# One VectorE product in two places of a recommendation tower, written as several smaller ones

## The diff under test

`normalize` loops over pairs of features: 7 products of 2 x 64 numbers on each partition for the first half and 6 for the second, in place of one of 14 x 64 and one of 12 x 64. `scale` makes 4 products of 8 samples by 32 numbers in place of one of 32 samples. Reads, writes, strides and results are the same. The waits stand ahead of the first product as before, and the semaphore is raised by the last.

```diff
-                nc.vector.tensor_tensor(nrm[:, :, f0:f0 + n].rearrange("p d n -> p n d"), emb[t % 2][:, f0:f0 + n, :],
-                                        rstd_n[:, f0:f0 + n].unsqueeze(2).broadcast_to([P, n, D]), ALU.mult).then_inc(nrm_ready, 1)
+                for f in range(f0, f0 + n, 2):
+                    last = nc.vector.tensor_tensor(nrm[:, :, f:f + 2].rearrange("p d n -> p n d"), emb[t % 2][:, f:f + 2, :],
+                                                   rstd_n[:, f:f + 2].unsqueeze(2).broadcast_to([P, 2, D]), ALU.mult)
+                last.then_inc(nrm_ready, 1)
...
-                nc.vector.tensor_tensor(V[t % 2][:, :, c, :, :, 0:NP].rearrange("e h m q p -> e h (m q) p"), yb[c % 2][:, :, :, :],
-                                        rstd_y[c % 2][:, :].rearrange("e (h s) -> e h s", h=2).unsqueeze(3).broadcast_to([P, 2, 16, NP]),
-                                        ALU.mult).then_inc(y_scaled, 1)
+                for j2 in range(2):
+                    for m in range(0, 4, 2):
+                        s = 16 * j2 + 4 * m
+                        last = nc.vector.tensor_tensor(V[t % 2][:, j2, c, m:m + 2, :, 0:NP].rearrange("e m q p -> e (m q) p"),
+                                                       yb[c % 2][:, j2, 4 * m:4 * m + 8, :],
+                                                       rstd_y[c % 2][:, s:s + 8].unsqueeze(2).broadcast_to([P, 8, NP]), ALU.mult)
+                last.then_inc(y_scaled, 1)
```

## The computation

```python
y = layer_norm(jnp.einsum('bnd,ed->bne', sparse_t, Ws), gs, bs)   # 26 features a sample
y = jnp.einsum('bne,pn->bep', y, Wsi)                             # mixed into 32
y = layer_norm(y, gsi, bsi)
T = jnp.concatenate([x[:, None, :], jnp.swapaxes(y, 1, 2)], axis=1)
Z = jnp.einsum('bnd,bmd->bnm', T, T)
out = layer_norm(Z[:, TRIL_I, TRIL_J] @ Wl.T, gl, bl)             # then three dense layers
```

## The kernel as it stood

| what | us |
|---|---|
| median of 3 runs (662.34 to 663.91) | 663.4 |
| the profiled execution's own time | 663.65 |
| its span in the profile | 661.8 |
| TensorE matmuls busy | 524.8 (79%) |
| VectorE busy | 507.5 (77%) |
| GpSimd busy | 447.5 (68%) |
| ScalarE busy | 296.7 (45%) |
| the part of the span with gathers being issued | 3.0 to 576.3 |

### Its profile

One profiled execution on the slowest core, in us unless ns is written; L12 is line 12 of the kernel. 1 busy time (PEld: TensorE's weight loads), 2 busy tenths in 40 slices (PEclk: granted clock), 3 DMA queues, 4 the chain that ended last, 5 costly groups with the idle time before them and its releaser, 6 DMA issues.

```text
span 661.8 us, 17224 instructions
## 1 busy us (share of the span) xinstructions
PE 524.8 (79%) x6955; PEld 399.7 (60%) x6955; DVE 507.5 (77%) x705; ACT 296.7 (45%) x730; POOL 447.5 (68%) x422
## 2 busy tenths in 40 slices
PE   1644757966979897998979897979699797997986
PEld 1444545644666665675757575666567575766655
DVE  3597889998796979697978978797959787787500
ACT  0501424463555555364636464554536453645422
POOL 6777777777777777777777777777777777600000
PEclk9999889997989999899989998999989998999999
DMA  8211111111111111111111111111111111100000
GB/s 192 79 21 34 26 25 34 25 33 25 32 27 33 27 36 26 33 26 33 26 25 33 26 34 26 33 26 33 26 33 26 26 24 25 24 2 2 3 1 1
DMA packets 22607, 20.20 MB, mean 31 GB/s; under 512 B 12016, under 2 KB 14720, under 8 KB 22528
## 3 DMA queue, kind: packets, MB, share of 16 engines
q0 software_dynamic: 13312, 13.66, 10.7%
q1 hardware_dynamic: 8400, 4.33, 2.5%
q10 hardware_dynamic: 816, 1.11, 0.5%
HBM read 19.07 MB, written 0.01 MB: 29 GB/s over the span
## 4 chain that ended last, share of the span: by engine, by line
PE 43%; POOL 19%; issue 14%; DVE 10%; DMA 6%; ACT 6%; SPq 2%; ACTq 0%; DVEq 0%; POOLq 0%
POOL emb L255 19%; PE b_l L396 10%; PE b_l L418 8%; PE b_y L342 6%; DMA emb<-in_tbl,idx 5%; PE b_mix L330 4%; PE b_z L354 4%; PE b_a L321 3%; PE b_a L312 3%; ACT mixed L505 2%; SPq L208 2%; ACT sq_o L567 1%; PE b_l L425 1%; DVE byn L786 1%; DVE nrm L777 1%
## 5 line engine op out<-in xcount | busy, mean ns | idle before, releaser
L255 POOL DMA_INDIRECT emb<-in_tbl,idx x416 | 446.8, 1074 | 128.0 <-issue 120.1
L510 ACT ACTIVATE sq<-yb 128x1024 f32<-128x1024 f32 x64 | 67.7, 1058 | 156.6 <-DVE yb L791 156.6
L791 DVE TENSOR_TENSOR yb<-b_y,bias_y 128x1024 f32<-128x1024 f32 x64 | 78.2, 1222 | 38.0 <-PE b_y L342 36.6
L342 PE MATMUL b_y<-mixed,projw 64*128 64x512 f32 x256 | 74.3, 658 | 19.4 <-ACT mixed L505 19.3
L312 PE MATMUL b_a<-ident,emb 128*128 128x128 f32 x208 | 40.3, 313 | 56.9 <-DMA emb<-in_tbl,idx 42.9
L798 DVE TENSOR_REDUCE var_y<-sq 128x32 f32<-128x1024 f32 x64 | 77.8, 1215 | 6.7 <-ACT sq L510 5.6
L806 DVE TENSOR_TENSOR V<-yb,rstd_y 128x1024 f32<-128x1024 f32 x64 | 78.5, 1226 | 2.2
L330 PE MATMUL b_mix<-mix,byn 128*128 128x128 f32 x512 | 77.1, 300 | 0.0
L494 ACT ACTIVATE embt<-b_a 128x512 f32<-128x512 f32 (+1 forms) x64 | 33.0, 515 | 95.5 <-PE b_a L312 95.4
L396 PE MATMUL b_l<-wlt,zt 128*128 128x512 f32 x160 | 72.9, 603 | 0.5 <-ACT zt L561 0.5
L321 PE MATMUL b_a<-gram_w,embt 128*128 128x128 f32 x416 | 68.8, 312 | 5.7 <-ACT embt L494 5.3
(11 more groups left out here) (131 smaller groups left out, 699.1 us busy)
## 6 DMA issues: line engine op xcount, KB each, us to landing
emb<-in_tbl,idx POOLq DMA_INDIRECT x416, 2.5
dense<-in_r_dense_t SPq DMA_DIRECT2D x16, 128.0 KB, 2.2
V<-in_L_rec_Wl ACTq DMA_DIRECT2D x1, 1056.0 KB, 5.2
w<-in_W_top SPq DMA_DIRECT2D x2, 512.0 KB, 6.3
w<-in_W_top SPq DMA_DIRECT2D x1, 768.0 KB, 5.2
out_y<-y_sb SPq DMA_DIRECT2D x16, 0.5 KB
idx<-in_ids SPq DMA_DIRECT2D x1, 195.0 KB
wd<-in_L_rec_Wd SPq DMA_DIRECT2D x1, 128.0 KB
```

The source lines that it names most:

```text
L255: pool.indirect_dma_start(out=emb[t % 2][:, f, :], out_offset=None, in_=tables[f], in_offset=bass.IndirectOffsetOnAxis(ap=idx[:, t, f:f + ...
L342: last = nc.tensor.matmul(b_y[:, j2, :], projw[r, :], mixed[c % 2][r, :], start=True, stop=True, tile_position=(64 * j2, 0))
L510: nc.scalar.activation(sq[:, :, :, :], yb[c % 2][:, :, :, :], ACT.Square, scale=NP ** -0.5).then_inc(y_squared, 1)
L791: nc.vector.tensor_tensor(yb[c % 2][:, :, :, :].rearrange("e h s p -> e (h s) p"), b_y[:, :, :].rearrange("e h (s p) -> e (h s) p", p=NP), ...
```

## Timing with the edit

Run time went down by 5.5%.

The changed kernel takes 628.23 us (median of 9 runs, 623.98 to 629.29) against 663.33 us before; the ratio is 0.9453, 95% interval 0.9425 to 0.9481. That is 35 us less, where 632 was forecast. The profiled execution took 626.92 us, its span is 624.9. TensorE's granted clock over the span was 0.93 before and 0.98 now, which explains little of the 35 us: an execution of the kernel before at 0.966 took 661.5 us, and one of the changed kernel at 0.946 took 628.6.

A forecast was written before the change was run, and what follows sets the result against it. The prediction took GpSimd's gathers, stretched by VectorE's SBUF products, to bound the kernel. From 663.65 us it took 33.1 of stretch and added 0.8 (third tile) and 0.6 (end): 632.0 us, range 621 to 648.

The forecast's parts named there:

- The bound: GpSimd's 416 gathers set the pace up to 576 us; products with both inputs in SBUF stretch them, 54.1 us in all.
- The second rival: Stretch comes from something running beside the products; gathers keep their 54.1 us, time 665.1 us; chance 4%.
- A gather gets its turn between pieces: On GpSimd, a gather begun during a split product waits only for the current piece, as the trace showed twice.
- the first rival: A gather gets no turn inside a train and waits for its whole end; time 688 us; chance 5%.
- The remaining stretch: Gathers wait half a piece on average, 10.6 us in `scale` and 6.9 in `normalize`: 17.5 in place of 50.6 us.
- The length of the trains: On VectorE, the pieces of `scale` take 1.44 us together, those of the halves of `normalize` 2.14 and 1.81 us.
- The start: Third tile, where VectorE has no slack: gathers, further ahead, come to wait for the pair products, +0.8 us.
- The tail: Behind the last gather, the chain runs through one split `normalize` product and one `scale`: +0.6 us.
- Who is late next: GpSimd stays the bound by little: gathers need 33.6 us a tile, VectorE is busy 31.1, TensorE keeps some 1.7 in hand.
- The third rival: VectorE or TensorE takes over as bound, some 0.2 to 0.9 us more a tile: 640 to 647 us; chance 15%.

The follow-up runs named there:

- half_long: Kernel before, long products, but from the third tile on the second half of each batch is not gathered (output not the reference's): 614.32 us.
- norm_only: Changed kernel with `scale` put back to one instruction, so only `normalize` is split: 641.15 us, ratio 0.9664.
- scale_only: Changed kernel with `normalize` put back to one instruction per half, so only `scale` is split: 641.36 us, ratio 0.9688.
- half_split: Changed kernel, split products, but from the third tile on the second half of each batch is not gathered (output not the reference's): 617.27 us.
- hybrid: Changed kernel with `scale` split only in quarters 14 to 63 and one instruction elsewhere: 627.07 us, ratio 0.9460.
- single: Changed kernel with `normalize` one feature at a time (14 and 12 products of 64 numbers): 640.21 us, ratio 0.9628.

## Afterwards

### Why the prediction was right, and where it was not

**The bound, right.** GpSimd sets the pace through its gathers, and the products with two SBUF inputs stretch them. `half_long` shows the first by taking gathers away (614 us), `norm_only` and `scale_only` the second, product by product. The second rival, something that runs beside the products, falls with them.

**A gather gets its turn between pieces, right at this size.** In the changed kernel no gather waited for more than one piece. The two places in the earlier trace rows were a sound guide for trains of 4 and 7 pieces, 0.34 and 0.225 us apart. They would have misled for 14 pieces 0.137 apart, where the first rival sets in.

**The remaining stretch, the mis-sized term.** I put 17.5 us ("on average half of one"); it was 6.6 (5.3 and 1.3), and with the smaller stretch in the preparation the gathers' busy time fell by 44.3 us, not 33.1. Half of the distance between pieces was the wrong figure. The earlier trace rows had the better one: a gather that began 0.11 us behind the start of an L777 of 1.74 us lost 1.39, so a product holds a gather for some 0.2 to 0.3 us less than it lasts. For a piece of 0.42 us that is about 0.2 us, for one of 0.384 about 0.1, and the largest stretches in this trace are 0.21 and 0.11 (the same pieces of `scale` reached 0.26 in `half_split`). The mean was 0.09 us in `scale` and 0.03 in `normalize`, where I had 0.17 and 0.145.

**The length of the trains.** `scale`, 1.44 us, as forecast. `normalize` was forecast at 2.14 and 1.81 and takes 1.76 and 1.52: pieces 0.225 us apart for the 0.218 that 128 numbers take at 1.7 ns leave almost no fixed part, the lower bound that the earlier trace rows had given. With that the products cost VectorE 0.9 us more a tile, where 1.6 had been worked out.

**The start, too low.** The 0.8 us for the third tile became one pause of 3.68 us on GpSimd and two of 0.8 and 0.7; the pauses rose by 4.3 us beyond the usual ones. The place was right (VectorE busy 21.4 of 22.4 us from 85.0 to 107.4), and so was the delay: the pair products that GpSimd waits for end at 99.0 us, before at 98.1. What I had not carried through is that the gathers had come forward by then, by 4.0 us at the one that began at 92.88 before, and meet the pair products at nearly the old time. The halt takes back all but 0.7 us of it: the gather of 99.85 stood at 100.56 before. In `hybrid` they end at 98.1 and the pause is 3.48 us all the same. TensorE's granted clock is no cause of it, 0.85 over that stretch before and after.

**The tail, too low.** 0.6 us was forecast; from the last batch's transposes on it takes 1.9 us more. By the traces above, some 0.3 of that is the pieces, less than the forecast, and 1.6 goes with 3.4 us at the lower clock, which the sum had no term for. Why the clock fell in some executions and not in others stays open.

**Who is late next, right in kind.** GpSimd stays the bound by little, as forecast. TensorE's waits for a tile's first gather, 2.44 and 3.98 us before, are 0 to 2.5, and a tile takes 32.8 us where 33.6 was worked out; the same working with 6.6 us of stretch in place of 17.5 gives 32.9. The third rival (VectorE takes over) did not come: `half_split` prices the split at 3 to 5 us for the whole kernel.

The sum by the traces' own numbers: 661.8 - 44.3 + 4.5 (GpSimd's pauses and its start) + 1.0 (TensorE begins the last batch 3.4 us behind the last gather, before 2.4) + 1.9 = 624.9 us of span. The forecast of 632 was 5 us above the profiled 626.9 because a stretch over-counted by 11 us was half paid for by 6 us of costs under-counted at both ends. The mechanism was right; that the number came so close is in part luck, as these errors have opposite signs and one of the costs is the clock's.

The rule of "VectorE: DVE Perf Modes" in the Trainium skill that spoke against the change, a fixed cost per instruction, holds as measured for `scale` (0.07 us each) and hardly for `normalize`; VectorE's busy time rose by 12.1 us where the estimate from that rule was 22. In either case it falls on an engine with slack.

### What to carry to other kernels

Where GpSimd issues indirect DMAs without a pause, look at the spread of their durations before anything else: a few long ones that end at a fixed distance behind another engine's instructions are a stall that no share of busy time shows. Cutting the instruction that blocks is cheap if the engine that runs it has slack; here a product with strided stores was cut at almost no cost. There is a best size: trains of 4 and 7 pieces, 0.34 and 0.225 us apart, served here. Longer pieces hold the gathers for longer, and in trains of 14 pieces 0.137 us apart gathers lost their turn. When an engine comes forward, ask which wait it will meet with the time it has gained: here a gain of 4.0 us shrank to 0.7 at the first pause. And before a difference of 1 or 2 us is put down to an edit, compare the granted clock of the two stretches.

### What the runs showed of the hardware that was not expected

A gather can lose its turn for a whole train of short products: in `single`, 26 of 47 gathers lost over 0.2 us and up to 0.96, while the same pieces with a semaphore between them (0.305 us apart) held none for over 0.05. Why gathers in the first six pieces of such a train are let through and later ones not was not tried, and stays open.

TensorE's clock fell to the lower level for 3.4 us behind the last gather in seven of the 13 traces and for longer in two, and these ends took 1.3 to 5.3 us longer than the four without. Traces with split and with unsplit products are on both sides.

The cut of a product whose stores step by 128 bytes cost 0.9 us of VectorE time in all for 176 more instructions; a contiguous one cost 0.07 us each.
